# Q by three products of high and low halves, with VectorE subtracting the high half of turned x

### What does this kernel compute?

```
q = einsum('bsi,ihd->bshd', layernorm(x), Wq).reshape(b, s, KVH, G, HD).sum(axis=3)   # 4 heads of 32
k = einsum('bsi,ihd->bshd', ctx, Wk);  v = einsum('bsi,ihd->bshd', ctx, Wv)
attn = softmax(where(mask, q @ k.T, -inf) / HD ** 0.5)
x = x + tanh(g_xattn) * ((attn @ v) @ Wo)
logits = layernorm(x) @ gate_w + gate_b        # the best 2 of 8 experts, capacity 1280 each
x = x + tanh(g_ffn) * sum over the chosen experts of share * (relu(xin @ w1 + b1) @ w2 + b2)
```

### Which lines change?

`wq_sum` is split once, at the start, into a high and a low half. ScalarE's copy of each quarter of turned x now writes a high half, and VectorE subtracts it from the bank to write a low half. The four float32 products of Q become twelve float32r products. A quarter's bank is free after VectorE's subtraction (`LOWS` names the steps with one), where it was free after ScalarE's copy.

```diff
+        wq_parts = (sb("wq_hi", [P, ND, P], F32R), sb("wq_lo", [P, ND, P], F32R))
...
-        xT = sb("xT", [P, ND, S])
+        xT = (sb("xT_hi", [P, ND, S], F32R), sb("xT_lo", [P, ND, S], F32R))
...
-        LOWS = [J_K, J_Q]
+        LOWS = [J_K, J_X, J_X + 1, J_X + 2, J_X + 3, J_Q]
...
-                        to = {"c": cT[:, k], "x": xT[:, k], "k": k_flat[0][:], "q": q_flat[0][:],
+                        to = {"c": cT[:, k], "x": xT[0][:, k], "k": k_flat[0][:], "q": q_flat[0][:],
...
-                    last.then_inc(prepared, 1)
+                    then(last)
+                    then(nc.vector.tensor_copy(wq_parts[0][:], wq_sum[:]))
+                    nc.vector.tensor_tensor(wq_parts[1][:], wq_sum[:], wq_parts[0][:].bitcast(F32), ALU.subtract)\
+                        .then_inc(prepared, 1)
...
-                            hi, lo = k_flat if j == J_K else q_flat
+                            what, k = A_STEPS[j]
+                            hi, lo = (xT[0][:, k], xT[1][:, k]) if what == "x" else \
+                                (part[:] for part in (k_flat if what == "k" else q_flat))
                             dve.wait_ge(a_hi, n * NA + j + 1)
-                            nc.vector.tensor_tensor(lo[:], ring_bank("A", j), hi[:].bitcast(F32), ALU.subtract)\
+                            nc.vector.tensor_tensor(lo, ring_bank("A", j), hi.bitcast(F32), ALU.subtract)\
                                 .then_inc(a_lo, 1)
...
+                elif what == "q":
+                    for c in range(part * ND // 2, (part + 1) * ND // 2):
+                        pe.wait_ge(a_lo, n * len(LOWS) + LOWS.index(J_X + c) + 1)
+                        last = product(nc, bank, wq_parts[0][:, c], wq_parts[1][:, c], xT[0][:, c], xT[1][:, c],
+                                       c == 0, c == ND - 1)
                 else:
-                    of, w, j_of = (xT, wq_sum, J_X) if what == "q" else (cT, wk_raw, J_C)
                     for c in range(part * ND // 2, (part + 1) * ND // 2):
-                        pe.wait_ge(a_hi, n * NA + j_of + c + 1)
-                        last = nc.tensor.matmul(bank, w[:, c], of[:, c], start=(c == 0), stop=(c == ND - 1))
+                        pe.wait_ge(a_hi, n * NA + J_C + c + 1)
+                        last = nc.tensor.matmul(bank, wk_raw[:, c], cT[:, c], start=(c == 0), stop=(c == ND - 1))
```

### Where does the old version spend its time?

How to read it: one execution, slowest core, us unless ns; L and a number is a source line. 1 busy time by engine, 2 the same in 40 slices (tenths; PEclk the granted TensorE clock), 3 DMA queues, 4 the chain that set the end, 5 groups by cost and what they waited for, 6 DMA issues and landing times.

```text
span 2622.0 us, 40626 instructions
## 1 busy us (share of the span) xinstructions
PE 2456.2 (94%) x13121; PEld 2033.3 (78%) x13121; DVE 928.0 (35%) x2086; ACT 1087.8 (41%) x2051; POOL 570.4 (22%) x872
## 2 busy tenths in 40 slices
PE   5889888989848999999999999999999999999998
PEld 3656666666626898899889889988988988898897
DVE  2556565666533224123212311421331142133111
ACT  2656666666624334234333423432342243343222
POOL 2234545455461111011111101111110111110000
PEclk8999999999968999999999999999999999999999
DMA  9655656665415224113312411421240142133101
GB/s 191 186 171 156 178 159 175 161 186 164 132 58 154 65 45 116 34 33 109 70 29 57 106 29 33 121 62 25 69 104 19 33 136 47 29 81 81 13 12 16
DMA packets 205636, 238.75 MB, mean 91 GB/s; under 512 B 44784, under 2 KB 112144, under 8 KB 205456
## 3 DMA queue, kind: packets, MB, share of 16 engines
q1 hardware_dynamic: 183264, 194.30, 26.5%
q0 software_dynamic: 22192, 42.15, 9.3%
HBM read 142.86 MB, written 59.98 MB: 77 GB/s over the span
## 4 chain that ended last, share of the span: by engine, by line
PE 69%; DMA 0%; DVE 0%; ACT 0%; POOL 0%; issue 0%; SPq 0%; POOLq 0%; DVEq 0%; ACTq 0%
PE h_ps L67 11%; PE h_ps L69 11%; PE h_ps L68 11%; PE y_ps L69 11%; PE y_ps L68 11%; PE y_ps L67 11%; PE t_ps L1216 1%; DMA b_rows<-in_b 0%; POOL out_rows L1098 0%; POOLq L908 0%; ACT y_sb L1126 0%; DVE xT_lo L1159 0%; SPq L1028 0%; DVE w_lo L1165 0%; SPq L1030 0%
## 5 line engine op out<-in xcount | busy, mean ns | idle before, releaser
L1142 ACT ACTIVATE h<-h_ps,b1T 128x384 f32<-128x384 f32 (+1 forms) x384 | 237.1, 617 | 1167.5 <-PE h_ps L69 1167.5
L1190 DVE TENSOR_TENSOR h_lo<-h,h_hi 128x384 fp32r<-128x384 f32 (+1 forms) x384 | 232.0, 604 | 1282.1 <-ACT h_hi L1143 1282.1
L67 PE MATMUL h_ps<-xT_hi,w_lo 128*128 128x384 f32 (+1 forms) x1536 | 545.9, 355 | 3.0 <-DVE xT_lo L1159 1.5
L69 PE MATMUL h_ps<-xT_hi,w_hi 128*128 128x384 f32 (+1 forms) x1536 | 545.9, 355 | 0.0
L68 PE MATMUL h_ps<-xT_lo,w_hi 128*128 128x384 f32 (+1 forms) x1536 | 544.2, 354 | 0.0
L67 PE MATMUL y_ps<-w_hi,h_lo 128*128 128x512 f32 x1280 | 505.3, 395 | 0.0
L69 PE MATMUL y_ps<-w_hi,h_hi 128*128 128x512 f32 x1280 | 503.2, 393 | 0.0
L68 PE MATMUL y_ps<-w_lo,h_hi 128*128 128x512 f32 x1280 | 502.1, 392 | 0.0
L1098 POOL DMA_INDIRECT out_rows<-y_sb,give x80 | 131.7, 1646 | 882.6 <-ACT y_sb L1126 865.6
L67 PEld LDWEIGHTS h_ps<-xT_hi,w_lo 128*128 128x128 f32 x1536 | 289.1, 188 | 36.6 <-issue 5.5
L68 PEld LDWEIGHTS h_ps<-xT_lo,w_hi 128*128 128x128 f32 x1536 | 289.1, 188 | 30.9
(11 more groups left out here) (121 smaller groups left out, 2437.6 us busy)
## 6 DMA issues: line engine op xcount, KB each, us to landing
staged<-in_w SPq DMA_DIRECT2D x256, 256.0 KB, 2.9
ctx_sb<-in_ctx SPq DMA_DIRECT2D x16, 1024.0 KB, 6.1
x_sb<-in_x SPq DMA_DIRECT2D x16, 1024.0 KB, 7.3
x_again<-in_x SPq DMA_DIRECT2D x64, 256.0 KB, 4.1
out_rows<-x SPq DMA_DIRECT2D x64, 256.0 KB, 3.0
xn_table<-xn SPq DMA_DIRECT2D x64, 256.0 KB, 2.5
k_stack<-k_hi SPq DMA_DIRECT2D x128, 64.0 KB
k_stack<-k_lo SPq DMA_DIRECT2D x128, 64.0 KB
```

Of the source, the lines that this page charges most:

```text
L67: nc.tensor.matmul(out, w_lo, x_hi, start=start, stop=False)
L69: return nc.tensor.matmul(out, w_hi, x_hi, start=False, stop=stop)
L1142: nc.scalar.activation(h[:, g % 2, 0:n], h_ps[:, g % 2, 0:n], ACT.Relu, bias=bias)
L1190: nc.vector.tensor_tensor(h_lo[:, g % 2, 0:n], h[:, g % 2, 0:n], h_hi[:, g % 2, 0:n].bitcast(F32), ALU.subtract).then_inc(h_lo_set, 1)
```

### How fast was the old version?

| | us |
|---|---|
| time, median of 3 | 2620.25 (2616.7 to 2620.82) |
| the profiled execution: its time, its span | 2623.73, 2622.0 |
| TensorE busy | 2456.2 (94%) |
| VectorE busy | 928.0 (35%) |
| ScalarE busy | 1087.8 (41%) |
| 300 to 400 us (attention): TensorE, VectorE, ScalarE busy | 89.28, 61.35, 63.75 |

### What was predicted before the run?

It took the end of Q to set each next sequence's start: -0.74 + 0.65 + 0.8 is +0.7 us a sequence, taken as +0.6, times 16 about +9 us, so 2629 us, 2611 to 2644 in 8 of 10 cases.

### Faster or slower?

New time over old: 1.006, so slower.

The kernel after took 2636.67 us (median of 4, 2631.94 to 2638.25), beside 2620.16 us of the kernel before: +16.5 us, ratio 1.006 with a 95% interval of 1.0046 to 1.0074. The profiled execution of after is the shortest of its four: its span is 2630.2 us, beside 2622.0 us before. So the traces show the places of the loss, the timed runs its size.

A forecast was written before the change was run, and what follows sets the result against it.

The forecast's parts named there:

- The end of Q therefore sets when the next sequence starts, and what delays or shortens Q counts 16 times.: Attention phase: the first score product waits 2.62 us for stacked q, so Q's end was taken to set each sequence's start.
- the gain of 12 us in the sum: Q's products on TensorE: 0.74 us saved a sequence, about 12 us in all.
- TensorE saves 0.74 us a sequence by the products.: Q's two halves, 3.44 us a sequence, replaced by twelve reduced-type products of 0.225 us each, 2.7 us.
- The last turn of x waits 0.65 us more.: Last turn of x, waiting 1.15 us for ScalarE's copy, will also wait for a subtraction: +0.65 us a sequence.
- the next stall: Rank product ahead of Q's second half, taking the same bank as the fourth subtraction: another 0.8 us a sequence.
- VectorE comes late to the fourth subtraction, and the rank product stalls 0.8 us.: VectorE, held by two subtractions, reaches the fourth late, about 387.2; the rank product could start near 386.35: 0.8 us stall.
- The bank is held until the subtraction.: Four VectorE subtractions a sequence, about 0.61 us each, stand in the path because x's bank comes free only afterwards.
- Some may be absorbed.: Waits elsewhere may absorb part of the +0.7 us a sequence, so +0.6 was taken.
- the range: Time of the whole kernel after the change: 2611 to 2644 us in 8 of 10 cases.

The follow-up runs named there:

- the subtractions alone: Kernel before, float32 products of Q kept, plus four VectorE subtractions of turned x into an unread tile, bank held until each: 2640.12 us, ratio 1.0053.

### Why was the prediction right in its direction and wrong in its sum?

The kernel became slower, by 16.5 us where 9 were forecast. The main cause of the measured outcome is VectorE's time. The four subtractions, 0.6 us each, stand in its program behind the masks of slots 7, 8 and 9 of a sequence's 16, where it has hardly a gap: 0.74 us of idle time in 7.71 us before. Its way from the mask of slot 6 to the reciprocal of the softmax's sums grew from 7.46 to 9.98 us a sequence, and q's low half, the last thing needed before 16 DMAs stack q for the next sequence, came 2.67 us later. With the same four subtractions cut to 16 of 512 columns, and the rest as in the change but for one product of three that reads x's high half again, the ratio to before fell from 1.006 to 1.0008.

- *"The end of Q therefore sets when the next sequence starts, and what delays or shortens Q counts 16 times."* This step failed, and with it the gain of 12 us in the sum. Between q's low half and the start of its stack lay 1.94 us a sequence in which the DMA queue was still issuing K's stack and transfers of rows, so an earlier Q moved nothing and a later one was free up to there. The twelve products without the subtractions took 1.0014 times the time before, though q's low half came 0.39 us earlier. With 8 of K's 16 DMAs taken away, the kernel before took 0.9898 times its time. A wait of the score product for the stacked q was read as a wait for Q; it named the transfer, and the transfer waited for its queue. In the changed kernel that gap is nearly gone (0.22 us), and there q's low half comes 0.65 us earlier than with the subtractions alone; the times, 1.0060 and 1.0053 times that of before, show no gain from it.
- *TensorE saves 0.74 us a sequence by the products.* Mis-sized: six of them take 1.48 us, so twelve 2.96 where 2.7 was forecast, and the saving is 0.48 us. With the products alone 0.39 us came through to q's low half. Q's second half stands behind the turn of the inverse, which comes from VectorE's reciprocal, and that came no earlier (7.44 us behind the mask of slot 6, for 7.46).
- *The last turn of x waits 0.65 us more.* Mis-sized: the third turn waits too, 1.52 us where it hadn't waited, and the last 1.65 for 1.15. All waits for the low half of x came to 45 us in 14 sequences, for 12.4 us on the copy before: 2.3 us more a sequence, where 1.45 was forecast with the next stall.
- *VectorE comes late to the fourth subtraction, and the rank product stalls 0.8 us.* The mechanism was right, and 0.84 us is the stall in the sequence that the profile shows. That the size fits is in part luck: the product was free to start 9.8 us behind the mask of slot 6 and the subtraction ended at 10.6, where the forecast's times come to 7.9 and 8.8. The account of VectorE's order was the part that carried the direction.
- *The bank is held until the subtraction.* The prediction put the delay down to that as much as to VectorE's time. With the bank free at ScalarE's copy and the same subtractions kept, reading the weights in SBUF instead, the time was 1.0091 times that of before: the waits moved from the turns of x to the turn of the inverse.
- *Some may be absorbed.* 1.72 of the 2.67 us were, by the queue's gap, which went from 1.94 to 0.22 us. The remaining 0.95 us delayed the start of q's stack. In the two traces a whole sequence grew by 0.69 us; how the 16.5 us of the timed runs divide is not shown, since the traced execution of the changed kernel is its fastest.

So the sum held two errors of opposite sign, a gain that wasn't there and a delay that was taken too small. That the time lay in the range is their difference, and in that part luck.

A page of the Trainium skill, VectorE: DVE Perf Modes, in its section on the TRN2 errata, gives a float32 tensor_tensor add of N elements (N+151)/0.96 ns, 691 ns for 512. The trace agrees for the subtraction, 0.69 us, though the next operation starts 0.60 us behind its start.

### What carries over to other kernels?

Where an engine waits for a DMA, look at the queue that issued it before putting the wait down to the data. Here the data was ready 1.94 us before the queue took it up: fewer DMAs ahead of it helped (0.9898 times the time before), and data that came 0.39 us earlier bought nothing (1.0014). A saving on the engine with the highest busy share was paid for here with work on one that was busy for 61 of 100 us in the attention phase and had hardly a gap in just those slots; count the work of an in-order engine from the slot's first operation to the last result that somebody waits for. To tell a held buffer from an engine's time, shorten the operation and keep its place, and free the buffer and keep the operation: here the first took the loss away and the second didn't.

### What did the runs show of the hardware?

Issuing was the surprise: K's stack is 16 DMAs of 64 KB, and the queue issues one in 0.62 us (four in 2.49), 10 us for K and 10 for q in a sequence of 44. The Trainium skill, in DMA: Bandwidth & Descriptors, section Issuing engines are not separate DMA queues, says that issuing from several engines saves only the initiating time, "which is usually small relative to the DMA itself". Here the measurement decides: 0.62 us of issuing stand beside 2.0 us from issue to landing (K's stack in the page of after), the 32 of a sequence are issued one behind the other, and halving K's was worth 1.0% of the kernel. Issuing some of them from another engine was not tried.
